# Weighed sums of a graph attention made turned, with their denominators on the tensor engine

### What is the reference?

```python
def _graph_mha(x, adj_mask, Wq, bq, Wk, bk, Wv, bv):
    ...
    scores = jnp.einsum('bqhd,bkhd->bhqk', q, k) * scale
    scores = jnp.where(adj_mask[:, None, :, :], scores, NEG_INF)
    attn = jax.nn.softmax(scores, axis=-1)
    out = jnp.einsum('bhqk,bkhd->bqhd', attn, v).reshape(B, N, Hd)   # this step
    return out
...
h0 = _graph_mha(nodes_embed, adj_mask, Wq0, bq0, Wk0, bk0, Wv0, bv0)
x1 = jnp.concatenate((nodes_embed, h0), axis=-1)
h1 = _graph_mha(x1, adj_mask, Wq1, bq1, Wk1, bk1, Wv1, bv1)
x2 = jnp.concatenate((x1, h1), axis=-1)
out = jax.nn.relu(x2 @ Wout + bout)
```

### What was edited?

`weigh` now holds 32 columns of values (one head) as the stationary operand and moves the probabilities through. Each head writes its own 32 partitions of the bank, so the sums come out turned, features on partitions. The denominators are products of 32 columns of ones with the probabilities, into the other half of the bank; each then stands on all 32 partitions of its head. The turning of the rows of h0 and h1 on TensorE is gone. `normalise` takes the reciprocal of 128 x 256 denominators where it took 128 x 8. The bias and the split read the normalised tile in SBUF.

```diff
-                        for h in range(j, HEADS, 2):
-                            for g in range(U):
-                                a = U * (h // 2) + g
-                                o = (g * HEADS + h) * (HD + 1)
-                                nc.tensor.matmul(bank_of(work)[:, o:o + HD + 1], prT_hi[l][r][:, j, a, :], v_hi[l][r][:, g, h, :],
-                                                 start=True, stop=False)
...
+                    for part in (prT_hi, prT_lo):
+                        for h in range(HEADS):
+                            nc.tensor.matmul(head(h)[:, TOK:2 * TOK], ones_t[:, 0:HD],
+                                             part[l][r][:, h % 2, U * (h // 2):U * (h // 2 + 1), :].rearrange("p a q -> p (a q)"),
+                                             start=part is prT_hi, stop=False, skip_group_check=True)
+                    for g in range(U):
+                        for values, part in ((v_hi, prT_hi), (v_lo, prT_hi), (v_hi, prT_lo)):
+                            for h in range(HEADS):
+                                last = nc.tensor.matmul(head(h)[:, g * T:(g + 1) * T], values[l][r][:, g, h, :],
+                                                        part[l][r][:, h % 2, U * (h // 2) + g, :], start=False,
+                                                        stop=g == U - 1 and part is prT_lo, skip_group_check=True)
                     last.then_inc(fill[BANK[work]], 1)
...
-                    nc.vector.reciprocal(rden[l][r][:, :], o[:, :, HD]).then_inc(rden_set, 1)
-                    dve.wait_ge(rden_set, normalised(l, u) + 1)
-                    nc.vector.tensor_tensor(hn[l][r][:, :, :].rearrange("p u (h d) -> p (u h) d", d=HD), o[:, :, 0:HD],
-                                            rden[l][r][:, :].unsqueeze(2).broadcast_to([P, U * HEADS, HD]),
+                    nc.vector.reciprocal(rden[l][:, :], bank_of(work)[:, TOK:2 * TOK]).then_inc(rden_set[l], 1)
+                    dve.wait_ge(rden_set[l], u + 1)
+                    nc.vector.tensor_tensor(hn[l][r][:, :], bank_of(work)[:, 0:TOK], rden[l][:, :],
                                             ALU.mult).then_inc(empty[BANK[work]], 1)
...
+                def sums_hi(l, dst, u, r):
+
+                    act.wait_ge(empty[BANK[f"sums{l}"]], n(f"sums{l}", u) + 1)
+                    nc.scalar.activation(dst[:, 0, :], hn[l][r][:, :], ACT.Identity, bias=bv[l]).then_inc(h_hi[l], 1)
...
+                def sums_lo(l, dst, u, r):
+                    dve.wait_ge(h_hi[l], u + 1)
+                    nc.vector.scalar_tensor_tensor(out=dst[:, 1, :], in0=hn[l][r][:, :], scalar=bv[l], in1=dst[:, 0, :],
+                                                   op0=ALU.add, op1=ALU.subtract).then_inc(h_lo[l], 1)
...
-                    "rows_h0": lambda u, r: turn_rows(hn[0][r], empty[BANK["sums0"]], n("sums0", u) + 1, "rows_h0", u),
...
-                    "rows_h1": lambda u, r: turn_rows(hn[1][r], empty[BANK["sums1"]], n("sums1", u) + 1, "rows_h1", u),
```

More of the change, by code:

```diff
@@ L33 @@
 ORDER = (("rows_x", 0), ("output", 3), ("sums0", 1), ("qkv0", 0), ("probs1", 2),
-         ("rows_h0", 1), ("scores0", 0), ("gate", 4), ("ranks", 5), ("sums1", 2), ("qkv1", 1), ("rows_h1", 2),
+         ("scores0", 0), ("gate", 4), ("ranks", 5), ("sums1", 2), ("qkv1", 1),
          ("probs0", 0), ("scores1", 1))
@@ L46 @@
 SP_ORDER = (("rows_x", -3), ("halves2", 3))
-BANK = {"rows_x": "V", "rows_h0": "Q", "rows_h1": "X", "q0": "Q", "k0": "X", "q1": "O", "k1": "Q", "v0": "V",
+BANK = {"rows_x": "V", "q0": "Q", "k0": "X", "q1": "O", "k1": "Q", "v0": "V",
         "v1": "V", "output": "X", "sums0": "O", "sums1": "V", "scores0": "S", "scores1": "S", "probs0": "T",
         "probs1": "T", "gate": "X", "ranks": "X"}
-HIGH = ("rows_x", "rows_h0", "rows_h1", "q0", "k0", "v0", "q1", "k1", "v1")
+HIGH = ("rows_x", "q0", "k0", "v0", "q1", "k1", "v1")
 def due(work, u, units):
@@ L212, in gnn_moe_kernel @@
         kT = [ring(2, f"k{l}T", [P, 2, TOK], F16) for l in range(2)]
-        v_hi = [ring(4, f"v{l}_hi", [P, U, HEADS, HD + 1], F16) for l in range(2)]
+        v_hi = [ring(4, f"v{l}_hi", [P, U, HEADS, HD], F16) for l in range(2)]
         v_lo = [ring(4, f"v{l}_lo", [P, U, HEADS, HD], F16) for l in range(2)]
@@ L219, in gnn_moe_kernel @@
         nmax = [ring(2, f"nmax{l}", [P, 2, 2 * U]) for l in range(2)]
-        rden = [ring(2, f"rden{l}", [P, U * HEADS]) for l in range(2)]
-        hn = [ring(2, f"hn{l}", [P, U, D]) for l in range(2)]
+        rden = [sb(f"rden{l}", [P, TOK]) for l in range(2)]
+        hn = [ring(2, f"hn{l}", [P, TOK]) for l in range(2)]
         bout_part = [sb(f"bout_part{k}", [P, D], BF16) for k in range(2)]
@@ L239, in gnn_moe_kernel @@
         out_done = [sem(f"out_done{k}") for k in range(SCATTERS)]
-        ident_set = sem("ident_set")
+        ident_set, ones_set = sem("ident_set"), sem("ones_set")
         b_turned, b_ready = sem("b_turned"), sem("b_ready")
@@ L250, in gnn_moe_kernel @@
         fill, hi, empty = [{name: sem(f"{name}_{what}") for name in "XQVO"} for what in ("fill", "hi", "empty")]
-        rden_set = sem("rden_set")
+        rden_set = [sem("rden0_set"), sem("rden1_set")]
+        h_hi, h_lo = [sem("h0_hi"), sem("h1_hi")], [sem("h0_lo"), sem("h1_lo")]
         S_fill = [sem(f"S_fill{j}") for j in range(2)]
@@ L464, in _ @@
                 nc.gpsimd.tensor_copy(ident_b[:, :], ident[:, :]).then_inc(ident_set, 1)
+                nc.gpsimd.memset(ones_t[:, :], 1.0).then_inc(ones_set, 1)
                 nc.gpsimd.memset(blank[:, :], 0).then_inc(blank_set, 1)
@@ L489, in constants @@
                     nc.gpsimd.memset(half_c[:, :], -0.5)
-                    nc.gpsimd.memset(ones_t[:, :], 1.0)
                     nc.gpsimd.memset(room[:, :], 0.0)
@@ L719, in probs_hi, with rows_hi @@
                                              ACT.Copy).then_inc(T_hi[j], 1)
-                def rows_hi(dst, bias, work, u):
+                def sums_hi(l, dst, u, r):
+                    act.wait_ge(empty[BANK[f"sums{l}"]], n(f"sums{l}", u) + 1)
+                    nc.scalar.activation(dst[:, 0, :], hn[l][r][:, :], ACT.Identity, bias=bv[l]).then_inc(h_hi[l], 1)
+                def rows_hi(dst, work, u):
                     act.wait_ge(fill[BANK[work]], n(work, u) + 1)
                     src = bank_of(work)[:, 0:TOK]
[L725 to L731, removed]
+                    nc.scalar.activation(dst[:, 0, :], src, ACT.Copy).then_inc(hi[BANK[work]], 1)
+                    if u == 0:
+                        layer_1_weights()
+                        layer_norm_root(act, 1)
                 def qkv_hi(l, u, r):
@@ L781, in _ @@
                 steps(ACT_ORDER, {
-                    "rows_x": lambda u, r: rows_hi(xT[r], None, "rows_x", u),
+                    "rows_x": lambda u, r: rows_hi(xT[r], "rows_x", u),
                     "qkv0": lambda u, r: qkv_hi(0, u, r),
@@ L785, in _ @@
                     "probs0": lambda u, r: probs_hi(0, u, r),
-                    "rows_h0": lambda u, r: rows_hi(h0T[r], bv[0], "rows_h0", u),
+                    "rows_h0": lambda u, r: sums_hi(0, h0T[r], u, r),
                     "qkv1": lambda u, r: qkv_hi(1, u, r),
@@ L789, in _ @@
                     "probs1": lambda u, r: probs_hi(1, u, r),
-                    "rows_h1": lambda u, r: rows_hi(h1T[r], bv[1], "rows_h1", u),
+                    "rows_h1": lambda u, r: sums_hi(1, h1T[r], u, r),
                     "norm2": normalise_again,
@@ L829, in _ @@
                 nc.vector.memset(held_v[:, :], 0.0)
-                for l in range(2):
-                    for r in range(4):
-                        nc.vector.memset(v_hi[l][r][:, :, :, HD:HD + 1], 1.0)
                 row_statistics(0, LN_ENDS[0])
@@ L862, in probs_lo, with rows_lo @@
                                                 ALU.subtract).then_inc(T_empty[j], 1)
-                def rows_lo(dst, bias, work, u):
+                def sums_lo(l, dst, u, r):
+                    dve.wait_ge(h_hi[l], u + 1)
+                    nc.vector.scalar_tensor_tensor(out=dst[:, 1, :], in0=hn[l][r][:, :], scalar=bv[l], in1=dst[:, 0, :],
+                                                   op0=ALU.add, op1=ALU.subtract).then_inc(h_lo[l], 1)
+                def rows_lo(dst, work, u):
                     dve.wait_ge(hi[BANK[work]], n_high(work, u) + 1)
                     src = bank_of(work)[:, 0:TOK]
[L867 to L875, removed]
+                    nc.vector.tensor_tensor(dst[:, 1, :], src, dst[:, 0, :], ALU.subtract).then_inc(empty[BANK[work]], 1)
+                    if u == 0:
+                        row_statistics(per, LN_ENDS[1])
+                        layer_norm_sums(dve, 1)
                 def qkv_lo(l, u, r):
@@ L894, in maxima @@
                                                 axis=AX.X, op=ALU.max, negate=True).then_inc(S_max[j], 1)
[L896 to L902, removed]
                 def normalise(l, u, r):
                     work = f"sums{l}"
```

(42 more changed lines are left out.)

### Where does the old version spend its time?

One profiled execution on the slowest core, in us unless ns is written; L12 is line 12 of the kernel. 1 busy time (PEld: TensorE's weight loads), 2 busy tenths in 40 slices (PEclk: granted clock), 3 DMA queues, 4 the chain that ended last, 5 costly groups with the idle time before them and its releaser, 6 DMA issues. The chain is left out here.

```text
span 721.1 us, 22711 instructions
## 1 busy us (share of the span) xinstructions
PE 549.1 (76%) x8303; PEld 462.8 (64%) x8303; DVE 537.4 (75%) x1571; ACT 455.2 (63%) x1397; POOL 438.6 (61%) x883
## 2 busy tenths in 40 slices
PE   2799698988889889888898798973008888787872
PEld 1577476766767667767676676763008878787872
DVE  5789878888788887887988888874106777777772
ACT  3688596857858667677685776762006656565661
POOL 4162828777576585675866766646743565656563
PEclk9799788989989989998998998996558999999996
DMA  7987601111120110111201111001114444544420
GB/s 217 258 279 247 209 2 54 24 47 32 35 60 16 47 52 23 52 26 38 58 21 47 41 34 37 16 32 47 46 53 91 120 100 110 114 116 96 97 62 2
DMA packets 95437, 55.20 MB, mean 77 GB/s; under 512 B 49226, under 2 KB 91629, under 8 KB 95330
## 3 DMA queue, kind: packets, MB, share of 16 engines
q1 hardware_dynamic: 77138, 27.76, 16.4%
q0 software_dynamic: 5984, 13.13, 5.6%
q10 hardware_dynamic: 12208, 12.87, 5.3%
HBM read 17.78 MB, written 27.55 MB: 63 GB/s over the span
## 5 line engine op out<-in xcount | busy, mean ns | idle before, releaser
L750 ACT ACTIVATE pr<-bS,nmax 128x128 f32<-128x128 f32 x512 | 138.8, 380 | 59.8 <-DVE nmax L893 59.2
L670 POOL DMA_INDIRECT out<-ysum,rows x91 | 99.8, 1096 | 77.8 <-DVE ysum L1032 55.7
L893 DVE TENSOR_REDUCE nmax<-bS 128x4 f32<-128x512 f32 x128 | 82.1, 683 | 11.2 <-PE bS L1108 10.9
L1137 PE MATMUL bT<-ident,pr 128*128 128x128 f32 x512 | 77.3, 299 | 4.1 <-ACT pr L750 4.0
L657 POOL DMA_INDIRECT slots<-pay,slot x64 | 64.4, 1007 | 22.2 <-issue 19.5
L1019 DVE CAST staged<-staged 128x512 f16<-128x512 f32 x91 | 43.1, 474 | 43.2 <-ACT staged L810 37.8
L1137 PEld LDWEIGHTS bT<-ident,pr 128*128 128x128 f32 x512 | 65.6, 157 | 5.9 <-ACT pr L750 5.9
L1021 DVE TENSOR_TENSOR staged<-staged 128x512 f16<-128x512 f32 x91 | 63.0, 693 | 3.1
L589 POOL TENSOR_SCALAR ve<-mv 128x4 f32<-128x4 f32 x16 | 3.7, 234 | 80.2 <-DVE mv L934 80.2
L348 PE MATMUL bQ<-staged,experts 128*128 128x128 f16 x372 | 26.4, 222 | 31.9 <-issue 23.0
L810 ACT ACTIVATE staged<-bQ,bcols 128x128 f32<-128x128 f32 x124 | 35.5, 369 | 20.4 <-PE bQ L348 20.4
(11 more groups left out here) (245 smaller groups left out, 2078.1 us busy)
## 6 DMA issues: line engine op xcount, KB each, us to landing
slots<-blank ACTq DMA_DIRECT2D x5, 1496.0 KB, 6.1
rows<-slots SPq DMA_DIRECT2D x22, 264.0 KB
slots<-blank ACTq DMA_DIRECT2D x3, 1632.0 KB, 10.9
adj<-in_adj SPq DMA_DIRECT2D x32, 128.0 KB, 2.5
xs<-in_x SPq DMA_DIRECT2D x7, 512.0 KB, 7.5
staged<-slots SPq DMA_TRANSPOSE x91
out<-ysum,rows POOLq DMA_INDIRECT x91, 2.4
staged<-in_L_ffn_W SPq DMA_DIRECT2D x1, 1024.0 KB
```

What stands on the lines that cost most here:

```text
L670: nc.gpsimd.indirect_dma_start(flat, bass.IndirectOffsetOnAxis(rows[i // SET % SETS][:, i % SET, D:D + 1].bitcast(U32), 0), ysum[k][:, :], ...
L750: last = nc.scalar.activation(pr[l][r][:, j, a, :], bS[j][:, a * T:(a + 1) * T], ACT.Exp, bias=nmax[l][r][:, j, a:a + 1])
L893: nc.vector.tensor_reduce(nmax[l][r][:, j, :], bS[j][:, :].rearrange("p (a k) -> p a k", k=T), axis=AX.X, op=ALU.max, negate=True).then_in ...
L1137: last = nc.tensor.transpose(bT[j][:, a * T:(a + 1) * T], pr[l][r][:, j, a, :], ident[:, :])
```

### How long did it take before?

| stretch of the span, us | PE busy | DVE busy | ACT busy | POOL busy | granted clock |
|---|---|---|---|---|---|
| 25 to 120, attention | 78.12 | 82.28 | 69.22 | 49.49 | 0.90 |
| 120 to 420, attention | 258.18 | 250.84 | 215.66 | 206.11 | 0.90 |
| 420 to 500, attention | 63.95 | 62.16 | 51.71 | 49.33 | 0.88 |
| 500 to 525, between the stages | 1.48 | 3.56 | 2.10 | 18.34 | 0.50 |
| 525 to 721, experts | 138.54 | 124.09 | 105.39 | 106.75 | 0.92 |

### What was expected?

The prediction saw no attention engine idle for long and took DVE's wider reciprocal as deciding: 2.3 us per unit over 32 units, 74 us, less a small TensorE gain, makes 70 us more. It predicted 790 us, between 752 and 828 us.

### Faster or slower?

Slower: a run takes 8.8% more time than it did.

The turned kernel takes 786.13 us, the median of 4 runs (784.65 to 786.62). The kernel before, run beside it, takes 722.04 us (4 runs, 719.82 to 723.8). The ratio is 1.0879, with a 95% interval of 1.0855 to 1.0903: 64 us slower. The profiled execution after has a span of 784.5 us.

A forecast was written before the change was run, and what follows sets the result against it.

The forecast's parts named there:

- The size of the reciprocal: DVE in attention: the reciprocal of 256 elements per partition takes 1.75 us, where 128 x 8 took 0.18 to 0.20 us.
- That it can't all be hidden: DVE in attention: 3.1 us more per unit against about 2.4 us idle; at least 0.7 us per unit, 22 us, stays.
- Where it hides: DVE: layer 0's 1.55 us counts in full, ahead of h0T; about half of layer 1's disappears in the q1T wait.
- the sum of the forecast, 74 us: Both layers' reciprocals on DVE: 2.3 us per unit left unhidden, over 32 units 74 us.
- Occupation alone: DVE in attention: each wide reciprocal costs its 1.55 us more, less what DVE's waits hide.
- Small gain on TensorE: PE: two turns of 0.41 us per unit go, 8 matmuls per layer and unit come; taken as cancelling, with a small gain.
- Column groups: PE, the sums: four groups may overlap; if not, PE grows by one to three us per unit.
- the forecast's first case: PE: the four column groups overlap, and the sums cost about what they did.

### Why was the prediction right, and where two of its steps failed?

The main cause of the measured outcome is the reciprocal on VectorE, whose 8 elements per partition became 256 once each denominator stood on 32 partitions. It grew from 0.18 to 0.20 us to 1.73 to 1.75 us and runs 64 times. The kernel before with only a reciprocal as wide (264 elements, 1.78 to 1.80 us), and nothing else changed, took 788.16 us, and the turned kernel with only its reciprocals cut to 8 columns took 712.77 us, where the turned kernel itself takes 786.13 and the kernel before 722.04 us.

- **The size of the reciprocal: right.** From two small reciprocals of the kernel before (216 ns for 12 elements, 442 ns for 48) a pace of 6.3 ns per element and an estimate of 1.75 us were read; measured were 1.727 and 1.747 us. The Trainium skill, VectorE: DVE Perf Modes, section First, the fixed hardware budget, says that the reciprocal is an iterative divide with a repeat count of 8. The trace agrees in kind, with a price of 6.3 ns per element. A plain operation costs about 1.1 ns, an estimate by (424 - 152) / 252 from the multiply of 256 elements and a maximum of 4, so the ratio here is nearer to 6 than to 8.
- **That it can't all be hidden: right.** VectorE had 49 us idle in 300 us, and 3.1 us more per unit didn't fit. Between 120 and 420 us its busy time went from 251 to 279 us, and TensorE waited for it in two new places, for k0T and for hn (18.3 and 14.3 us).
- **Where it hides: wrong.** The forecast put the reciprocal of layer 0 in the time in full (50 us), since no wait of VectorE stands near it and TensorE waits for the h0T behind it, and that of layer 1 by half (25 us), since it stands just before the wait for q1T. With only layer 0's reciprocal cut to 8 columns the kernel took 740.1 us, with only layer 1's 744.2 us: 46.0 and 41.9 us less. VectorE's wait for q1T, 28.3 us in 300 us with both cut, fell to 13.2 us with only layer 0's wide and to 7.7 us with only layer 1's. So the idle time acts as one pool that either reciprocal uses. Nor was most of it in that one place, as the forecast had it: in the kernel before the wait for q1T was 22.6 of the 49 us, and 7.8, 5.3 and 4.1 us were waits for v_hi, for the scores in their bank and for pr0T_hi. The first of them, in either place, costs 27 to 31 us of its 50, the second 42 to 46. That the sum of the forecast, 74 us, met the measured 73.4 us was luck, as its parts were off in opposite directions.
- **Occupation alone: too simple.** The forecast priced each reciprocal by its own duration less what a wait hides, with no term for the bank that it holds longer. With narrow reciprocals and equally long extra ones behind the multiply, where nothing waits for their result, the kernel took 760.0 us. So 47 of the 73.4 us between 712.8 and 786.1 us come with the engine's time in either of the two places. The other 26 us come with the place ahead of the multiply, which holds back the normalised sums and the release of their bank; named waits of VectorE itself, 15.6 us in 300 us against 1.8 us, are where they show. Of these, 5.8 us follow the late release of the bank, and 9.8 us are waits for TensorE in or just behind stretches at its lower clock level. How the 26 us divide between the two stays open.
- **Small gain on TensorE: right in direction.** With narrow reciprocals the turned form is 10 us faster than the kernel before, where about 4 us had been taken off. But with the reciprocals wide it is worth nothing that shows: 786.1 us turned and 788.2 us not turned, where the reciprocals of the latter are 64 x 0.05 us = 3 us longer. That TensorE's saving then disappears in its waits for VectorE is likely, but was not tested. Which part of the turned form brings the 10 us was not separated.
- **Column groups: left open, now read.** Whether four column groups overlap was not known; they do, four matmuls of 128 columns in 0.05 to 0.06 us, and the sums of a layer and unit start within 0.51 us where they started within 0.58 us. So the forecast's first case held, that the sums cost about what they did.

### What carries over to other kernels?

Before a layout is turned, look what becomes of the small vector operations on it: a value that was one column per row can become a full tile, and an operation with a high price per element then outweighs the saved turns. Price it from the same operation at two other sizes in the trace at hand. And when an in-order engine is almost full, count its idle time once for all additions, and look separately at what they hold back.

### What did the runs show of the hardware beside this?

A small operation of VectorE took four times as long beside one of GpSimd. The reciprocal of layer 1 stands ahead of the sorting of tokens into classes, and its growth moved the sorting onto GpSimd's work. The timeline of the turned kernel:

```profile
299.44 0.63 POOL L563 TENSOR_TENSOR xn<-xs,rstd 128x256 f32<-128x256 f32 x1
299.48 0.61 DVE L955 TENSOR_TENSOR ab<-topf 128x4 f32<-128x4 f32 x1
300.02 0.15 DVE L956 TENSOR_TENSOR ab<-topf 128x4 f32<-128x4 f32 x1
300.15 1.08 POOL L566 TENSOR_SCALAR mask<-adj 128x256 bf16<-128x256 int32 x1
300.20 0.36 DVE L957 SCALAR_TENSOR_TENSOR code<-ab 128x4 f32<-128x4 f32 x1
```

The first of two operations of equal size ends with GpSimd's, after 0.61 us; the second takes 0.15 us. Over the span the mean of the first rose from 165 to 489 ns; with only layer 1's reciprocal cut to 8 columns it was 164 ns, with only layer 0's cut 439 ns. The Trainium skill, SBUF — State Buffer, section SBUF: two separate sides, says that a VectorE instruction with two SBUF inputs and a GpSimd instruction that reads SBUF take a shared pair of ports as an exclusive lock, and that the one that starts first holds it for the whole instruction. The trace agrees for the first operation: 0.61 us against 0.15 us, both inputs being in SBUF. For the last one shown, also with both inputs in SBUF, it agrees only in part: it took 0.36 us where it took 0.16 us before, but ended 0.67 us ahead of the GpSimd instruction that had started 0.05 us before it. The four operations of the sorting cost 22.3 us in all where they cost 10.3 us before.

TensorE's granted clock fell in places behind its waits for VectorE. The stretches of the turned kernel around one such place:

```profile
290.00:299.00 9.00, 4.63 (x86) 2.98 (x84) 8.79 (x30) 4.59 (x14) 5.89 (x7) 0.97 0.18 59
299.50:308.50 9.00, 8.82 (x91) 7.06 (x92) 6.37 (x16) 4.43 (x13) 2.26 (x3) 0.50 0.10 32
309.00:318.00 9.00, 6.79 (x108) 5.08 (x107) 8.90 (x15) 7.32 (x21) 6.14 (x17) 1.00 0.05 10
```

After waits of 2.11 us for h0T and 1.19 us for hn it ran at half, 1.2 of 2.4 GHz. In that stretch VectorE, which is nearly full elsewhere, waited 1.25 and 1.16 us for TensorE. Not every wait was followed by a fall: behind one of 1.19 us for hn that ended at 317.24 us the clock was 1.00 from 318 to 327 us. The mean between 120 and 420 us is 0.84 here, 0.90 in the kernel before and 0.94 with both reciprocals cut to 8 columns. What the clock alone costs was not isolated. A higher mean need not show in the time: with the long reciprocals behind the multiply, one execution had a mean of 0.918 over its span and took 757.93 us, another 0.882 and 758.46 us.
